# Layer 1's context attention: another layout of heads in the scores, the turns and the steps

**Profiler page.** The page is one execution under the profiler, slowest core; times in us unless marked ns, Lnnn a source line. Parts: engine busy times, 40 slices in busy tenths (PEclk is TensorE's granted clock), DMA queues, the critical chain, the costliest instruction groups (busy, mean ns, idle before and its releaser), DMA issues. The chain is left out here.

```text
span 1956.4 us, 36698 instructions; the slowest of 8 cores (1920.8 to 1956.4 us)
## 1 busy us (share of the span) xinstructions
PE 1418.8 (73%) x12588; PEld 1113.3 (57%) x12588; DVE 1256.5 (64%) x4419; ACT 822.5 (42%) x2365; POOL 769.0 (39%) x1117
## 2 busy tenths in 40 slices
PE   6989975677667557954558998854957674768768
PEld 5777754555455457922246776654955563556546
DVE  3568778999937855859954566656747644353532
ACT  3445554777724204622323444533631052313432
POOL 2689986777737416343311121223634000110200
PEclk9999995988869858977768778956977886879879
DMA  3000002410040011220021000023321002003000
GB/s 90 2 3 2 3 5 70 92 31 8 5 123 1 1 50 43 48 52 11 11 61 57 6 7 7 5 65 78 85 63 27 0 11 99 1 23 107 1 1 6
DMA packets 75751, 66.60 MB, mean 34 GB/s; under 512 B 18456, under 2 KB 69136, under 8 KB 75184
## 3 DMA queue, kind: packets, MB, share of 16 engines
q1 hardware_dynamic: 69968, 51.54, 9.5%
q0 software_dynamic: 5168, 11.87, 2.7%
q10 hardware_dynamic: 432, 0.86, 0.2%
HBM read 52.45 MB, written 11.80 MB: 33 GB/s over the span
## 5 line engine op out<-in xcount | busy, mean ns | idle before, releaser
L3350 DVE MATCH_REPLACE8 topk_W<-topk_m,topk_W 128x120 f32<-128x120 f32 x384 | 98.1, 265 | 0.0
L498 POOL TENSOR_TENSOR L1x_ss<-L1x_ss,neghalf 128x2 f32<-128x2 f32 x32 | 22.6, 707 | 182.8 <-DVE L1x_ss L886 182.8
L1374 DVE TENSOR_REDUCE L0self_mpad<-L0self_bank 128x8 f32<-128x1024 f32 x64 | 75.4, 1219 | 27.8 <-PE L0self_bank L1199 27.8
L1307 ACT ACTIVATE L0self_PT<-L0self_bank 128x1024 f32<-128x1024 f32 x64 | 65.5, 1023 | 42.9 <-PE L0self_bank L1214 42.9
L3344 DVE MAX8 topk_m<-topk_W 128x8 f32<-128x120 f32 x384 | 79.4, 267 | 0.0
L1214 PE MATMUL L0self_bank<-L0self_mT,L0self_sel 32*128 32x128 f32 x1024 | 75.9, 287 | 0.7 <-DVE L0self_mT L1389 0.4
L551 PE MATMUL L1x_bank<-L1x_q,L1x_k 32*120 32x128 f32 x1024 | 73.7, 285 | 0.3
L3214 PE MATMUL topk_bank<-topk_diag,topk_P 128*120 128x128 f32 x256 | 42.9, 320 | 41.4 <-issue 37.7
L1214 PEld LDWEIGHTS L0self_bank<-L0self_mT,L0self_sel 32*128 32x128 f32 x1024 | 63.5, 190 | 14.2 <-ACT L0self_mT L1320 6.5
L551 PEld LDWEIGHTS L1x_bank<-L1x_q,L1x_k 32*120 32x120 f32 x1024 | 61.5, 183 | 10.6 <-issue 3.8
L754 ACT ACTIVATE L1x_oT<-L1x_bank 128x128 f32<-128x128 f32 x32 | 8.9, 277 | 131.2 <-PE L1x_bank L579 131.2
(11 more groups left out here) (889 smaller groups left out, 4818.4 us busy)
## 6 DMA issues: line engine op xcount, KB each, us to landing
toeplitz<-s4d_kernel SPq DMA_DIRECT2D x8, 1024.0 KB, 6.7
L2experts_table<-in_L_experts SPq DMA_DIRECT2D x8, 514.5 KB, 7.2
L3experts_table<-in_L_experts SPq DMA_DIRECT2D x8, 514.5 KB, 8.3
L0ffn_W<-in_L_experts_w SPq DMA_DIRECT2D x1, 4096.0 KB
L1ffn_W<-in_L_experts_w SPq DMA_DIRECT2D x1, 4096.0 KB
L0ffn_finished<-L0ffn_z SPq DMA_DIRECT2D x9, 256.0 KB
L1ffn_finished<-L1ffn_z SPq DMA_DIRECT2D x9, 256.0 KB
L0ffn_rows<-X SPq DMA_DIRECT2D x1, 2048.0 KB, 6.5
```

Source lines behind the costliest of these rows:

```text
L1307: act.activation(PTs[n % 2][:, own], scores[:, own, :].rearrange("k j (c t) -> k j c t", t=T), ACT.Exp, scale=-scale).then_inc(P_ready[hal ...
L1374: dve.tensor_reduce(mpad[half][:, own, 0:4], scores[:, own, :].rearrange("t j (c k) -> t j c k", k=T), AX.X, ALU.max).then_inc(max_ready[h ...
L3350: dve.match_replace(W[n % 2][:, h, :], m8[n % 2][:, q, h, :], W[n % 2][:, h, :] if q else scores[:, h, :], TAKEN).then_inc(R.taken, 1)
```

**Starting point.**

| what | value |
|---|---|
| time, median of 3 runs | 1957.66 us (1948.89 to 1971.51) |
| the profiled execution: time, span of its slowest core | 1958.11 us, 1956.4 us |
| the eight cores' spans | 1920.8 to 1956.4 us |
| this stage's first and last start of an exponential | 1014.4 and 1270.1 us |
| TensorE busy in the span, in 1080:1270 | 73%, 174.02 of 190 us |
| VectorE, ScalarE, GpSimd busy in 1080:1270 | 118.02, 84.03, 39.13 us |
| granted clock in 1080:1270 | 0.85 of 2.4 GHz |
| ScalarE, mean of one: exponential, input copy (L745), last norm (L768), copy of the turned output (L754), copy of the attended (L772) | 1026, 299, 513, 277, 608 ns |
| VectorE, mean of one: squares, their sum, scaling to unit length, copy of the keys (L947) | 426, 420, 677, 658 ns |
| VectorE, mean of one: an addition of 128 columns from PSUM (L871), the output read (L840) | 281, 292 ns |
| GpSimd, mean of one: power (L498), tensor operation of 128 columns (L510) | 712, 456 ns |

**Reference program.**

```python
def _L1_xattn_ref(query, key, value, Wq, bq, Wk, bk, Wv, bv, Wo, bo, ln_gamma, ln_beta):
    Qp = query @ Wq + bq
    K = _l2norm(key @ Wk + bk)       # over all 128 features, not per head
    V = value @ Wv + bv
    Q = _l2norm(Qp)
    # 16 heads of 8 features
    scores = jnp.einsum('bhqd,bhkd->bhqk', Q, K) * SCALE
    attn = jax.nn.softmax(scores, axis=-1)
    out = jnp.einsum('bhqk,bhkd->bqhd', attn, V).reshape(B, Nq, EMBED_DIM)
    x = out @ Wo + bo + Qp
    return layernorm(x) * ln_gamma + ln_beta
```

**Change tried.** Layer 1's context attention gets a function of its own. The keys are projected with features on partitions by one product, and VectorE multiplies them by four masks of rows, so that four copies, each with one head of every 32-row group, take the place of the padded and turned keys. The query is scaled and turned unpadded by one transpose, and it lies in two buffers, so that its turn is put ahead of the output projection in TensorE's step. The 16 score products go out in one run over all four row groups, after the exponentials of the batch before. The keys' norm is put into the scale of the exponential; its sum of squares is a product with a column of ones. Two heads share a column group in the attended values, so that two transposes take the place of four. The context of all batches is loaded with the weights, and no longer batch by batch.

```diff
+class PairRows(Given):
+    def rows(self, K, Dh):
+        self.Dh, self.cleared = Dh, self.core.nc.alloc_semaphore(f"{self.name}_cleared")
+        self.sems.append(self.cleared)
+        self.V = [self.sb(f"V{k}", [K, 8, 4, 16]) for k in range(3)]
+        return self.V
+    def clear(self, pool):
+        for v in self.V:
+            pool.memset(v[:, :, 1:3, :], 0.0).then_inc(self.cleared, 1)
+            pool.memset(v[:, :, 0:4:3, self.Dh + 1:16], 0.0).then_inc(self.cleared, 1)
+            pool.memset(v[:, :, 0:4:3, self.Dh:self.Dh + 1], 1.0).then_inc(self.cleared, 1)
...
+    RING, GL = 8, 4
+    given = PairRows(core, name, "right")
+    p = "L1_xattn_"
+    wq, wk, wv = given.tile("wq", [D, D], I[p + "Wq"]), given.tile("wk", [DC, D], I[p + "Wk"]), given.tile("wv", [DC, D], I[p + "Wv"])
+    wo = given.tile("wo", [D, D], I[p + "Wo_by_pair"])
+    bqr, bvr, bor = (given.tile(n, [T, D], row_bc(I[p + n])) for n in ("bq", "bv", "bo"))
+    gam, bet = (given.tile(n, [T, D], row_bc(I[p + "ln_" + n])) for n in ("gamma", "beta"))
+    bk, heads = given.tile("bk", [128, 1], col(I[p + "bk"])), given.tile("heads", [128, 4], I["head_rows"])
+    ctx = given.tile("ctx", [DC, B * K], I["ctxT"])
+    V = given.rows(K, Dh)
+    yield given
...
+    bank = s.psum("bank", [128, 8, 512])
+    scores = bank[0:K, 0:4, :]
+    q_ps, v_ps, y_ps, ssk_ps = bank[:, 4, 0:D], bank[0:K, 4, 128:128 + D], bank[:, 4, 256:256 + D], bank[0:K, 4, 384:385]
+    kT_ps, oT_ps = bank[:, 5, 0:K], bank[:, 5, 128:128 + T]
+    xT_ps, qT_ps = bank[:, 6, 0:T], bank[:, 6, 128:128 + T]
+    outT_ps, ho_ps = bank[:, 7, 0:2 * T], bank[:, 7, 2 * T:4 * T]
...
+                f, i, u = n + 1, n - 6, n - 10
+                if has(f):
+                    at(pool, kb_ready, f)
+                    if f >= 1:
+                        at(pool, ssk_psum, f - 1)
+                    pool.tensor_tensor(ksq[:], kb[f % 2][:], kb[f % 2][:], ALU.mult).then_inc(ksq_ready, 1)
+                    at(pool, qb_ready, f)
+                    pool.tensor_tensor(tile(kept, f), qb[f % 2][:], bor[:], ALU.add).then_inc(kept_ready, 1)
+                    at(pool, q_safe, f)
+                    at(pool, k_safe, f)
+                    if f >= 2:
+                        at(pool, P_ready[0], f - 2)
+                        at(pool, P_ready[1], f - 2)
+                        at(pool, qn_ready, f - 2)
+                    pool.tensor_tensor(rn[f % 2][:], safe[:], core.neghalf[:, 0:2], ALU.pow).then_inc(norm_ready, 1)
...
+                def score_products():
+                    if n >= 1:
+                        at(pe, P_ready[0], n - 1)
+                        at(pe, P_ready[1], n - 1)
+                    for c in range(4):
+                        for j in range(4):
+                            last = pe.matmul(scores[:, j, c * T:(c + 1) * T], k4[n % 2][rows(j), c, :], qTs[n % 2][rows(j), :], start=True, stop=True)
+                    last.then_inc(s_psum, 1)
+                def attended(a):
+                    for r in range(2):
+                        for j in range(4):
+                            last = pe.matmul(outT_ps[rows(j), a * T:(a + 1) * T], V[t % 3][:, 2 * j + a, 2 * r:2 * r + 2, :],
+                                             PTs[t % 2][:, j, 2 * a + r, :], start=r == 0, stop=r == 1, skip_group_check=True)
+                    if a == 1:
+                        last.then_inc(outT_psum, 1)
+                if f == 0:
+                    given.wait(pe)
+                if has(f):
+                    at(pe, xT_ready, f)
+                    if f >= 1:
+                        at(pe, qb_ready, f - 1)
+                        at(pe, v_ready, f - 1)
+                        at(pe, k_safe, f - 1)
+                        at(pe, kb_ready, f - 1)
+                    if has(d - 1):
+                        at(pe, y_read, d - 1)
+                        at(pe, oT_ready, d - 1)
+                    key = ctx[:, f * K:(f + 1) * K]
+                    pe.matmul(kT_ps, wk[:], key, start=True, stop=True).then_inc(k_psum, 1)
+                    pe.matmul(q_ps, xTs[f % 2][:], wq[:], start=True, stop=True)
+                    pe.matmul(v_ps, key, wv[:], start=True, stop=True).then_inc(qv_psum, 1)
+                if has(n):
+                    at(pe, q_ready, n)
+                    at(pe, k_ready, n)
+                    score_products()
+                if has(d):
+                    at(pe, outT_ready, d)
+                    for a in range(2):
+                        last = pe.transpose(ho_ps[:, a * T:(a + 1) * T], outT[:, a, :], core.ident[:])
+                    last.then_inc(ho_psum, 1)
+                if has(n + 2):
+                    if n + 2 >= 1:
+                        at(pe, xT_ready, n + 1)
+                    if has(n):
+                        at(pe, q_ready, n)
+                    pe.transpose(xT_ps, tile(X, n + 2), core.ident[:]).then_inc(xT_psum, 1)
+                if has(f):
+                    at(pe, ksq_ready, f)
+                    at(pe, qb_ready, f)
+                    at(pe, v_ready, f)
+                    pe.matmul(ssk_ps, ksq[:], core.ones[:, 0:1], start=True, stop=True).then_inc(ssk_psum, 1)
+                if has(d):
+                    at(pe, o_ready, d)
+                    if has(f):
+                        at(pe, kb_ready, f)
+                    pe.transpose(oT_ps, oSs[d % 2][:].rearrange("t h d -> t (h d)"), core.ident[:]).then_inc(oT_psum, 1)
+                if has(t):
+                    at(pe, P_ready[0], t)
+                    at(pe, P_ready[1], t)
+                    at(pe, v_ready, t)
+                    if t >= 1:
+                        at(pe, o_ready, t - 1)
+                    attended(0)
+                    attended(1)
+                if has(f):
+                    at(pe, qn_ready, f)
+                    if has(n + 2):
+                        at(pe, xT_ready, n + 2)
+                    pe.transpose(qT_ps, qn[:], core.ident[:]).then_inc(qT_psum, 1)
+                if has(d):
+                    at(pe, oT_ready, d)
+                    if has(f):
+                        at(pe, k_safe, f)
+                    pe.matmul(y_ps, oT[:], wo[:], start=True, stop=True).then_inc(y_psum, 1)
...
+                def exponentials(half):
+                    own = slice(2 * half, 2 * half + 2)
+                    at(act, s_psum, n)
+                    if half == 0:
+                        at(act, norm_ready, n)
+                    if n >= 2:
+                        at(act, outT_psum, n - 2)
+                    act.activation(PTs[n % 2][:, own], scores[:, own, :].rearrange("k j (c t) -> k j c t", t=T),
+                                   ACT.Exp, scale=rn[n % 2][0:K, 1:2]).then_inc(P_ready[half], 1)
+                if has(f):
+                    at(act, k_psum, f)
+                    if f >= 2:
+                        at(act, ksq_ready, f - 2)
+                        at(act, k_ready, f - 2)
+                    act.activation(kb[f % 2][:], kT_ps, ACT.Identity, bias=bk[:, 0:1]).then_inc(kb_ready, 1)
+                    at(act, qb_ready, f)
+                    if f >= 1:
+                        at(act, q_safe, f - 1)
+                    act.activation(junk[:], qb[f % 2][:], ACT.Square, accum_out=square[:]).then_inc(squared, 1)
+                if has(n):
+                    exponentials(0)
+                if has(n + 2):
+                    at(act, xT_psum, n + 2)
+                    act.activation(xTs[n % 2][:], xT_ps, ACT.Copy).then_inc(xT_ready, 1)
+                if has(u):
+                    at(act, shift2, u // GL)
+                    act.activation(tile(X, u), tile(rm, u % RING), ACT.Identity, bias=nm2[u // GL % 2][:, u % GL:u % GL + 1],
+                                   scale=rs2[u // GL % 2][:, u % GL:u % GL + 1]).then_inc(finished, 1)
+                if has(n):
+                    exponentials(1)
+                if has(d):
+                    at(act, oT_psum, d)
+                    if d >= 1:
+                        at(act, y_psum, d - 1)
+                    act.activation(oT[:], oT_ps, ACT.Copy).then_inc(oT_ready, 1)
+                if has(f):
+                    at(act, qT_psum, f)
+                    if n >= 1:
+                        at(act, s_psum, n - 1)
+                    act.activation(qTs[f % 2][:], qT_ps, ACT.Copy).then_inc(q_ready, 1)
+                if has(t):
+                    at(act, outT_psum, t)
+                    if t >= 1:
+                        at(act, ho_psum, t - 1)
+                    act.activation(outT[:], outT_ps.rearrange("p (a t) -> p a t", a=2), ACT.Copy).then_inc(outT_ready, 1)
...
+                f, d, e, i = n + 1, n - 2, n - 3, n - 7
+                if has(f):
+                    at(dve, qv_psum, f)
+                    if f >= 2:
+                        at(dve, kept_ready, f - 2)
+                    dve.tensor_tensor(qb[f % 2][:], q_ps, bqr[:], ALU.add).then_inc(qb_ready, 1)
+                    if f >= 3:
```

(195 more changed lines are left out.)

**After the run.** New time over old: 0.9692, so faster.

The changed kernel takes 1901.09 us (median of 4 runs, 1895.03 to 1935.46). Its ratio to the kernel before is 0.9692, with a 95% interval of 0.9597 to 0.9788. The time was forecast at 1906 us, between 1888 and 1928. Runs in which one half of the chip was disturbed are left out of every ratio here, so a ratio can differ a little from that of two medians.

The account below looks back on a forecast made before the run. TensorE was taken to bound the old 8.22 us step; in the changed kernel a 6.5 us loop would. Saving 1.7 us a step, 53 us over 31 steps, gave 1906 us, between 1888 and 1928.

Parts of the forecast that it names:

- TensorE bounds it: In the old stage's 8.22 us step, TensorE sets the pace: busy 174 of 190 us, some 7.5 us of a step.
- The scores fall from two runs of 1.14 us to one of 1.17: Score products on TensorE: two 16-instruction runs on two row groups become one over four, 1.1 us less per step.
- The turns are 0.9 us less of a step: On TensorE, eight turns of padded query and key (0.66 + 0.58 us) become one, about 0.9 us less.
- A new loop of 6.5 us: Changed step: scores, ScalarE's exponentials, turned-output copy, output projection, its read, projections and handovers form a loop of 6.5 us.
- The whole context loaded at once may cost a few us: Loading the whole context at once, beside the stage ahead, may cost a few us.

**Why the time was right, and two of its reasons wrong.**

**The main cause of the gain.** At the full TensorE clock a step of the stage fell from 7.40 to 6.00 us, because the change shortened the loop of waits that set it. On the slowest core the stage takes 62 us less, 58 of them in its 31 steps, and this is 38 of the 58 (27 steps, 196.7 to 158.9 us). The first four steps give 16 us more (37.7 to 21.6), and slower clocks cost 4 us less (20.4 to 16.6).

The 7.40 us were a loop between VectorE and TensorE: bias additions, squares and sum, scaled output on VectorE; its turn, attended values, output projection and eight turns of padded query and key on TensorE; then on VectorE the key copy, which waits for them, and 1.43 us of norms, ahead of the next bias additions. The change takes squares, sum and seven turns out of it, and the key copy no longer waits for turns. What shows the loop: with VectorE's norms put ahead of the key copy in the kernel before, and nothing else, the step fell to 6.53 us and the time by 30 us (1927.77 us, ratio 0.9844), half of the change's gain. The 6.53 us are TensorE's own work, busy 98% there, so the last half microsecond of the change needed its smaller amount of work, though no run adds only that.

**"TensorE bounds it."** Wrong at the full clock, and this is the step of the prediction that failed. It was read from a busy share of 92%, on one of the two cores with the lowest clock, 0.85. With the scores of the kernel before in one run over four row groups, TensorE worked 29 us less in the stage of core 0 and the step stayed at 7.40 us. The prediction divided the stage into 8.22 us steps of one kind; they were steps of 7.40 us at the full clock, set by the loop, of 8.9 to 9.5 us in slower stretches, where TensorE's amount counts, and, on that core, one of 17.1 us with a wait for a load.

**"The scores fall from two runs of 1.14 us to one of 1.17."** Right in size: 1.15 us measured. It was counted as gain in the step; in the kernel before it lies beside the loop and alone brought 0.6%, in slow stretches. In the changed kernel it lies on the loop: with the products put on two row groups at a time the run took 1.68 us and the step 0.5 us more. The Trainium skill, page "TensorE: Matmul & The Clock Gate", section "Part 3: Packing small matmuls — row/col tiling", says that products whose weights lie in different row groups overlap. The traces agree: the same 16 products took 1.15 us with four groups in turn and 1.68 us with two.

**"The turns are 0.9 us less of a step."** Too much: seven turns put back took 0.72 us, cost 0.40 us of a step at the full clock, and nothing in the time, since the clock then stayed full.

**"A new loop of 6.5 us."** Right in kind, with 0.5 us too much: 6.01 us at the full clock and 6.02 to 6.36 us as means of the cores. It was named link by link, with the wait of the projections for the output read of the shared bank; when that read was moved beside the projections the step fell to 5.39 us and the time to 1867.35 us. ScalarE's part was counted as the sum of four durations, 2.85 us. It took 2.55 us (1123.50 to 1126.05), though the exponentials had grown from 1.03 to 1.11 us, since each of ScalarE's instructions starts 0.1 us or so before the one ahead of it is over. The handovers came to 0.4 us, not 0.5, and the projections to 0.83, not 0.9. The forecast of 1906 us rests on this loop, set against the measured mean of 8.22 us, and on neither the bound before nor the scores, which is why it could hold with a wrong reason for the old step. That it came so close is in part luck. The mean step of the slowest core is 6.36 us, above the full-clock one by the steps at slower clocks, for which there was no term; the 0.5 us too much in the loop stood in for them. And the 8.22 us held a wait in the first steps that went away by something that it had booked as a cost.

**"The whole context loaded at once may cost a few us."** The sign is wrong as far as the traces show. The first product of the stage starts, in the mean over the cores, at 993 to 999 us in the five kernels that load it at once and at 994 to 997 us in the three that load it batch by batch, so no cost is seen. The gain is in the first steps: loaded batch by batch, the context of one batch was in the queue behind 4,096 KB of the next stage's weights, landed after 14.3 us in place of 1.8 on the slowest core, and TensorE waited 7.29 us for it. No run has this load alone, so what it is worth of the 16 us stays open.

**The two buffers of the turned query and its turn ahead of the output projection** weren't given a term of their own. With one buffer and the turn behind, the kernel took 1900.12 us and 6.00 us a step: they bring nothing.

**What to carry to other kernels.**

An engine that is busy 92% need not be the bound: walk one step of the timeline, at one clock, from an instruction to its next occurrence, and see which links the change shortens. In a program whose engines work in order, look first for work that stands behind a wait and could fill it; here moving 1.4 us of norms ahead of a wait gave 30 us, half of what the rewritten stage gave. Look at the first steps of a stage by themselves: a mean over all steps hides a wait that comes once, as the 7.29 us for a small load behind a large one did. A bank of PSUM shared by an early and a late result can tie two steps together, as the output read did for 0.6 us a step.

**What the runs showed of the hardware.**

TensorE's clock followed the shape of the work more than any theory here had it. With seven useless turns added, busy 151.44 of 185.80 us, it stayed at 1.00 (2.4 GHz) on all eight cores; with the order of 16 products changed, it was at half (1.2 GHz) in 132 of 224 steps and nearly all through on core 4, 0.52 over the stage, while TensorE was busy 252.69 of 277.70 us. Part of that share is the half clock's own doing: the run of scores took 3.08 us at half clock and 1.68 at the full one. The changed kernel, busy 142.50 of 178.40 us on core 0, had 0.96. The Trainium skill, page "TensorE: Matmul & The Clock Gate", section "Part 1: The HAM clock gate", says that the slow clock is the default and that activity releases it. The run with more turns agrees; the one with two row groups doesn't, 91% busy at half clock. What sets the two apart stays open: no run here varies the order of products and the idle gaps separately. The clock is worth about 57 us in that kernel (73 us longer, 16 of them by the full-clock step), and it can hide the cost of a term, so a change in TensorE's work is best judged by steps of equal clock beside the time.
